# QKV bias as an extra weight row, rotation read from PSUM, and another order of loads and table splits in a two-layer windowed transformer

### What is the reference?

```python
# layer 0
h = layer_norm(x, ln1_g, ln1_b); windows of h
qkv = h @ w_qkv.T + b_qkv
q = [x1*cos - x2*sin, x2*cos + x1*sin]     # the same for k
out = softmax(q * hd**-0.5 @ k.T) @ v
x = x + gamma_1 * (out @ w_proj.T + b_proj)
x = x + gamma_2 * (gelu(layer_norm(x) @ w_fc1.T + b_fc1) @ w_fc2.T + b_fc2)
# layer 1
qkv = window(_ln(x, ln1_w, ln1_b)) @ qkv_w + qkv_b
attn = q * scale @ k.T
attn = attn + rel_h[..., :, None] + rel_w[..., None, :]   # q . Rh, q . Rw
x = x + softmax(attn) @ v @ proj_w + proj_b
x = x + gelu(_ln(x) @ fc1_w + fc1_b) @ fc2_w + fc2_b
```

### What does the change do?

The bias of q and k becomes the 65th row of the second weight block, against a row of ones in the activations (the v part of that row is zero). The tile of biased q and k and both broadcast bias loads are gone. DVE does the whole rotation, reading PSUM; GpSimd's part is gone. Layer 1's splits read PSUM too. The constants go first on ACT's queue, and SP waits for x before it queues the rest. GpSimd's converting DMAs go RW, WH, hot. GpSimd splits RW and PAD ahead of layer 1's fc1 weights, and DVE's part of PAD moves behind layer 0's `split_tokens`. Four dummy matmuls are added in the loading stage, and two before layer 0's QKV.

```diff
...
-WARM = {"load": (10, 0), "qkv": (0, 1), "stack": (8, 0), "second": (0, 0), "scores": (0, 6),
+WARM = {"load": (14, 0), "qkv": (2, 1), "stack": (8, 0), "second": (0, 0), "scores": (0, 6),
         "rel": (0, 0), "first": (0, 0), "maxima": (2, 1), "rows": (1, 1), "next_maxima": (0, 0), "first_exp": (0, 0),
...
         pad_limit, pad_score, key_scale = (consts[:, AT["pad"].start + k:AT["pad"].start + k + 1] for k in range(3))
-        WQ0, WQ1 = each("WQ0", [P, 3 * C]), each("WQ1", [C1, 3 * C])
-        b_qkv = each("b_qkv", [P, 3 * C])
+        WQ0, WQ1 = each("WQ0", [P, 3 * C]), each("WQ1", [C1 + 1, 3 * C])
         WP = each("WP", [P, 2, C])
...
         XL = each("XL", [P, NT], dt=F32R)
-        QK = each("QK", [P, 2, 2 * C])
         QS, KS = sb("QS", [P, 2, NH, ST], F32R), sb("KS", [P, 2, NH, ST], F32R)
...
-        loads = ("x", "consts", "wq0", "wq1", "bq0", "bq1", "wp0", "wp1", "wf0", "wf1", "w20", "w21", "bias0", "bias1",
+        loads = ("x", "consts", "wq0", "wq1", "wp0", "wp1", "wf0", "wf1", "w20", "w21", "bias0", "bias1",
                  "ones", "hot", "rw", "pad", "rh", "wh1")
...
         xh_act, xh_dve, xl_done = sem("xh_act"), sem("xh_dve"), sem("xl_done")
-        qk_mm, qk_done, v_mm, v_done = sem("qk_mm"), sem("qk_done"), sem("v_mm"), sem("v_done")
+        qk_mm, ones_row, v_mm, v_done = sem("qk_mm"), sem("ones_row"), sem("v_mm"), sem("v_done")
         cos_done, sin_done, rope_done = sem("cos_done"), sem("sin_done"), sem("rope_done")
...
+        def queries_keys(l, t, keys):
+
+            return heads((bank[QK_BANK[t]] if l else QKR[:, t, :])[:, C * keys:C * keys + C])
+
         def rel_parts(ap):
...
             load("x", X0[:], d["x"])
-            load("consts", consts[:], d["consts"])
+            sp.wait_ge(in_["x"], 16)
             load("ones", ONEf[:], d["one"])
...
                     load("wq1", WQ0[l][:], d["wqkv1"][0:P])
-                    load("wq1", WQ1[l][:], d["wqkv1"][P:C])
-                    load("bq1", b_qkv[l][:], d["bqkv1"].broadcast_to([P, 3 * C]))
+                    load("wq1", WQ1[l][:], d["wqkv1"][P:C + 1])
                     load("rw", RWf[:], d["rw"])
...
-            def queries_keys(l, t):
-                dve.wait_ge(qk_mm, 2 * l + t + 1)
-                if l == 0 and t == 0:
-                    dve.wait_ge(in_["bq0"], 16)
-                elif t == 0:
-                    dve.wait_ge(in_["bq1"], 16)
-                v.tensor_tensor(QK[l][:, t, :], bank[QK_BANK[t]][:, 0:2 * C], b_qkv[l][:, 0:2 * C], ALU.add)\
-                    .then_inc(qk_done, 1)
-
             def rotate(t):
-                dve.wait_ge(qk_done, t + 1)
-                v.tensor_tensor(heads(QKC[:, t, :]), heads(QK[0][:, t, :]),
-                                cos_t[:, t:t + 1, :].broadcast_to([P, 2 * NH, HD]), ALU.mult).then_inc(cos_done, 1)
-
-            def rotated(t):
+                n = HD // 2
+                dve.wait_ge(qk_mm, t + 1)
+                qk = heads(bank[QK_BANK[t]][:, 0:2 * C])
+                for k in range(2):
+                    v.tensor_tensor(heads(QKS[:, t, :])[:, :, n * k:n * k + n], qk[:, :, n - n * k:HD - n * k],
+                                    sin_t[:, t:t + 1, n * k:n * k + n].broadcast_to([P, 2 * NH, n]), ALU.mult)\
+                        .then_inc(sin_done, 1)
+                v.tensor_tensor(heads(QKC[:, t, :]), qk, cos_t[:, t:t + 1, :].broadcast_to([P, 2 * NH, HD]), ALU.mult)\
+                    .then_inc(cos_done, 1)
+                dve.wait_ge(sin_done, 2 * t + 2)
                 dve.wait_ge(cos_done, t + 1)
-                dve.wait_ge(sin_done, 2 * t + 2)
                 v.tensor_tensor(QKR[:, t, :], QKC[:, t, :], QKS[:, t, :], ALU.add).then_inc(rope_done, 1)
...
-                src = heads((QK[l] if l else QKR)[:, t, C * keys:C * keys + C])
-                dve.wait_ge(high[keys], 2 * l + t + 1)
+                src = queries_keys(l, t, keys)
+                dve.wait_ge(high[1 if l else keys], 2 * l + t + 1)
                 if keys:
...
             v.memset(half[:], -0.5)
+            for l in range(LAYERS):
+                last = v.memset(XG[2 * l][C1:C1 + 1, 1, :], 1.0)
+            last.then_inc(ones_row, 1)
             for l in range(LAYERS):
...
                         .then_inc(sine_signed, 1)
+                    dve.wait_ge(sine_signed, 1)
                 for t in range(2):
...
                     affine(l, 2 * l, 1, t, C1).then_inc(xg_dve, 1)
-                queries_keys(l, 0)
                 if l == 0:
                     rotate(0)
-                    queries_keys(l, 1)
-                    rotated(0)
                     rotate(1)
-                else:
-                    low_part(l, 0, 0)
-                    queries_keys(l, 1)
-                if l == 0:
-                    low_part(l, 0, 0)
-                    rotated(1)
+                low_part(l, 0, 0)
                 low_part(l, 0, 1)
...
                         padding_exp_sums()
-                if l == 0:
-                    padding_table_low()
                 normalise(l, 0)
...
                 split_tokens(l)
+                if l == 0:
+                    padding_table_low()
                 result(l)
...
-                src = heads((QK[l] if l else QKR)[:, t, C * keys:C * keys + C])
+                src = queries_keys(l, t, keys)
                 if keys == 0:
                     if l:
-                        act.wait_ge(qk_done, 2 * l + t + 1)
+                        act.wait_ge(qk_mm, 2 * l + t + 1)
                     else:
...
+            act.dma_start(consts[:], d["consts"]).then_inc(in_["consts"], 16)
             act.dma_start(WQ0[0][:], d["wqkv0"][0:P]).then_inc(in_["wq0"], 16)
-            act.dma_start(WQ1[0][:], d["wqkv0"][P:C]).then_inc(in_["wq0"], 16)
-            act.dma_start(b_qkv[0][:], d["bqkv0"].broadcast_to([P, 3 * C])).then_inc(in_["bq0"], 16)
+            act.dma_start(WQ1[0][:], d["wqkv0"][P:C + 1]).then_inc(in_["wq0"], 16)
             act.wait_ge(warm, 1)
...
-            def sine_half(t):
-
-                pool.wait_ge(qk_done, t + 1)
-                n = HD // 2
-                for k in range(2):
-                    g_.tensor_tensor(heads(QKS[:, t, :])[:, :, n * k:n * k + n],
-                                     heads(QK[0][:, t, :])[:, :, n - n * k:HD - n * k],
-                                     sin_t[:, t:t + 1, n * k:n * k + n].broadcast_to([P, 2 * NH, n]), ALU.mult)\
-                        .then_inc(sin_done, 1)
-
             def attention_bias(l):
...
-                pool.wait_ge(wf_split, LAYERS)
                 pool.wait_ge(in_["rw"], 16)
...
             pool.wait_ge(pads_set, 1)
-            g_.dma_start(KT[ST:P], d["hot"].unsqueeze(1).broadcast_to([P - ST, NH, NT])).then_inc(in_["hot"], 16)
             g_.dma_start(RW[0:ST, 0:2 * WS], d["rw"]).then_inc(in_["rh"], 16)
             g_.dma_start(WH[1][:], d["w11"]).then_inc(in_["wh1"], 16)
-            pool.wait_ge(sine_signed, 1)
-            sine_half(0)
-            sine_half(1)
+            g_.dma_start(KT[ST:P], d["hot"].unsqueeze(1).broadcast_to([P - ST, NH, NT])).then_inc(in_["hot"], 16)
+            pool.wait_ge(rope_done, 1)
             scale_projection()
...
             pool.wait_ge(down_scaled, 1)
+            split_tables()
             split_fc1(1)
-            split_tables()
             inverse_deviation(1)
...
                 mm(o, XG[2 * l][:, 0, tok], WQ0[l][:, cols], start=True, stop=False)
-                return mm(o, XG[2 * l][0:C1, 1, tok], WQ1[l][:, cols], start=False, stop=True)
+                return mm(o, XG[2 * l][0:C1 + 1, 1, tok], WQ1[l][:, cols], start=False, stop=True)
...
                 pe.wait_ge(in_[f"wq{l}"], 2 * 16)
+                pe.wait_ge(ones_row, 1)
                 for t in range(2):
...
                         if k in QK_BANK:
-                            pe.wait_ge(qk_done, 2 * l + QK_BANK.index(k) + 1)
+                            pe.wait_ge(low[1], 2 * l + QK_BANK.index(k) + 1)
                         for m in range(2):
...
                     elif k in QK_BANK:
-                        pe.wait_ge(qk_done, 2 + QK_BANK.index(k) + 1)
+                        pe.wait_ge(low[1], 2 + QK_BANK.index(k) + 1)
                     at, n = rel_block(b)
...
                     elif l == 0:
-                        pe.wait_ge(qk_done, 2)
+                        pe.wait_ge(low[1], 2)
                     keys = NT if t else NM
...
             scales = [bproj, bfc2]
-        arrays[f"wqkv{l}"] = wqkv
-        arrays[f"bqkv{l}"] = bqkv[None]
+        arrays[f"wqkv{l}"] = np.concatenate([wqkv, np.concatenate([bqkv[0:2 * C], np.zeros(C, np.float32)])[None]])
         arrays[f"wproj{l}"] = np.stack([wproj[0:P], np.concatenate([wproj[P:C], wproj[P:C]])], 1)
```

### Where does the old version spend its time?

How to read it: one execution, slowest core, us unless ns; L and a number is a source line. 1 busy time by engine, 2 the same in 40 slices (tenths; PEclk the granted TensorE clock), 3 DMA queues, 4 the chain that set the end, 5 groups by cost and what they waited for, 6 DMA issues and landing times.

```text
span 128.7 us, 2035 instructions; the slowest of 8 cores (123.0 to 128.7 us)
## 1 busy us (share of the span) xinstructions
PE 112.1 (87%) x778; PEld 90.5 (70%) x778; DVE 63.6 (49%) x160; ACT 49.1 (38%) x103; POOL 43.1 (33%) x59
## 2 busy tenths in 40 slices
PE   6769999597996069978998999999999998997992
PEld 6633497475983029857995488988979975784991
DVE  5352399989600143473046489645387422557002
ACT  0070035424775005025362277530132866504530
POOL 8097499998039800060006000000022220123000
PEclk9999999999999955999999999755556999999999
DMA  3999999999610000000000000000000000000001
GB/s 96 222 104 132 265 317 274 278 262 291 257 78 0 0 8 0 0 0 0 5 0 0 3 0 0 5 0 0 0 0 5 3 0 0 0 5 0 0 0 61
DMA packets 3849, 8.59 MB, mean 67 GB/s; under 512 B 384, under 2 KB 2048, under 8 KB 3840
## 3 DMA queue, kind: packets, MB, share of 16 engines
q1 hardware_dynamic: 2464, 5.93, 17.6%
q0 software_dynamic: 1008, 1.80, 5.7%
q10 hardware_dynamic: 368, 0.74, 4.0%
HBM read 8.27 MB, written 0.20 MB: 66 GB/s over the span
## 4 chain that ended last, share of the span: by engine, by line
PE 51%; DMA 16%; SPq 11%; DVE 8%; POOL 6%; issue 4%; POOLq 0%; ACT 0%; DVEq 0%
DMA W<-in_w 16%; SPq L279 11%; PE bank L1031 6%; PE bank L1020 5%; PE bank L1038 5%; PE bank L916 4%; PE bank L873 3%; PE bank L871 3%; PE bank L818 3%; PE bank L946 3%; PE bank L1004 2%; PE bank L817 2%; PE bank L947 2%; PE bank L846 2%; PE bank L965 2%
## 5 line engine op out<-in xcount | busy, mean ns | idle before, releaser
L1038 PE MATMUL bank<-ones 128*128 128x128 f32 x158 | 27.3, 321 | 1.0 <-DVE ones L475 1.0
L1038 PEld LDWEIGHTS bank<-ones 128*128 128x128 f32 x158 | 24.3, 230 | 3.6 <-issue 2.5
L405 DVE TENSOR_REDUCE smax<-bank 128x2 f32<-128x392 f32 (+1 forms) x24 | 13.9, 620 | 3.8 <-PE bank L916 3.6
L600 ACT ACTIVATE PT<-bank 128x452 f32<-128x452 f32 x24 | 12.6, 548 | 6.5 <-PE bank L947 6.0
L668 POOL TENSOR_TENSOR rstd<-veps,half 128x1 f32<-128x1 f32 x8 | 4.3, 552 | 29.1 <-DVE veps L318 29.1
L947 PE MATMUL bank<-mT,ONE 128*128 128x196 f32 (+1 forms) x48 | 12.7, 285 | 0.0
L947 PEld LDWEIGHTS bank<-mT,ONE 128*128 128x128 f32 x48 | 9.6, 200 | 0.0
L545 ACT ACTIVATE XG<-bank,consts 128x128 f32<-128x128 f32 (+1 forms) x8 | 3.7, 456 | 15.1 <-PE bank L812 15.1
L1031 PE MATMUL bank<-W,GT 128*128 128x192 f32 x48 | 9.1, 325 | 0.0
L709 POOL TENSOR_TENSOR WL<-W,WH 128x768 fp32r<-128x768 f32 x4 | 7.2, 1820 | 5.6 <-DMA W<-in_w 5.5
L539 ACT ACTIVATE QT<-bank 64x512 fp32r<-64x512 f32 (+4 forms) x13 | 6.9, 555 | 5.6 <-PE bank L873 3.6
(11 more groups left out here) (123 smaller groups left out, 226.4 us busy)
## 6 DMA issues: line engine op xcount, KB each, us to landing
W<-in_w SPq DMA_DIRECT2D x2, 768.0 KB, 18.2
W<-in_w SPq DMA_DIRECT2D x2, 576.0 KB, 19.7
bias<-in_bias SPq DMA_DIRECT2D x2, 384.0 KB, 16.4
KT<-in_hot POOLq DMA_DIRECT2D x1, 768.0 KB, 21.1
WH<-in_w POOLq DMA_DIRECT2D x1, 768.0 KB, 23.8
WP<-in_wproj SPq DMA_DIRECT2D x2, 192.0 KB, 14.8
WQ<-in_wqkv ACTq DMA_DIRECT2D x1, 288.0 KB, 4.6
b_qkv<-in_bqkv ACTq DMA_DIRECT2D x1, 288.0 KB, 10.1
```

The costliest lines, as they stand in the source:

```text
L405: v.tensor_reduce(smax[t][l][:, i // 2, ODD * (i % 2):ODD * (i % 2) + 2], bank[S_BANKS[u % 3]][:, 0:2 * keys].rearrange("p (h k) -> p h k" ...
L600: a.activation(PT[:, h, :], bank[ST_BANKS[h % len(ST_BANKS)]][:, 0:SROW], ACT.Exp).then_inc(p_exp, 1)
L1038: mm(bank[k][:, 0:P], ones[:], ones[:], start=True, stop=True)
```

### What were the times without the change?

| | us |
|---|---|
| time, median of 3 runs (lowest to highest) | 130.85 (129.89 to 134.75) |
| the profiled execution's own time | 130.86 |
| its span on the slowest core, core 3 | 128.7 (mean granted clock 0.907) |
| span of core 2 | 126.4 (mean granted clock 0.838) |
| span of core 7, the shortest | 123.0 |
| core 3, TensorE busy | 112.1 (87%) |
| core 3, DVE, ACT, GpSimd busy | 63.6, 49.1, 43.1 |
| DVE's wait for GpSimd's PAD, cores 0 to 7 | 8.2, 10.7, 1.5, 10.2, 11.5, 3.7, 7.8, 5.5 |
| TensorE's wait behind it for DVE's ON, cores 0, 1, 3, 4, 6, 7 | 3.4, 5.9, 5.5, 6.7, 3.1, 0.9 (none listed on cores 2 and 5) |

### What was expected?

TensorE's chain bounds the slowest core, except at the PAD wait. Core 3 gains 5.5 + 1 + 2.5 + 0.3 = 9.3 us, to 121.5; core 2 reaches 123.6; time is 2.2 above span. Predicted 123.5 us, range 119.5 to 127.

### What happened to the run time?

New time over old: 0.904, so faster.

The changed kernel takes 118.23 us (median of 4 runs, 117.01 to 120.35); the kernel before, timed beside it, 131.43 us. The ratio is 0.904, with a 95% interval of 0.887 to 0.921. The profiled execution took 117.01 us, and its slowest core is now core 5.

A forecast was written before the change was run, and what follows sets the result against it.

The forecast's parts named there:

- the hole: End of layer 0's attention: TensorE idles 5.5 us while DVE waits 10.2 us for PAD; all 5.5 us off core 3.
- The sum for core 3: Core 3's whole span: PAD wait, clock behind it, start and layer 1's bias together give 9.3 us, leaving 121.5.
- The start: Layer 0's QKV and second tile's rotation, with dummy matmuls: 2.5 us gained as a whole.
- the hole with its clock: End of layer 0's attention on core 3: 5.5 us of wait, plus 1 us back of about 1.7 lost to clock.
- The new risk that was named: Layer 0's second norm: late fc1 work on GpSimd delays it 1 to 2 us; at worst 129.5 us (slower: chance 0.02).
- the rotation: Second tile at the start, 15.2 to 19.0 us: from PSUM on DVE alone it takes 1.9 us, so 1.9 less.
- TensorE's speed in QKV: Layer 0's QKV matmuls at half speed, 1.62 us against 0.81; more dummies may raise it earlier but cost 0.9 us.
- The bias row: Layer 1: the bias gone, counted at 0.3 us.
- The slowest core: Core 2, 126.4 us span, clock 0.838, loses nothing at PAD: gains 2.8 us, to 123.6; slowest span 119 to 124.

### Why the prediction got the direction and the hole right, and the size wrong

The forecast was 123.5 us, with 119.5 to 127 as its range; 118.2 lies below it.

**The main cause.** The change removes two delays that lie in a row in layer 0: a slow start (rotation shared by DVE and GpSimd, bias copy, slow QKV, late constants), and a hole at the end of the attention, where DVE waited for a table of layer 1. As long as the hole is there it hides most of what the start gains, since its end hardly moves: with the table's work put back alone, core 3 began its scores 6.8 us sooner than before the change, but had the table only 1.8 us sooner. That kernel took 127.1 us; with the rotation, the splits and the bias put back instead, it was 126.9 us; with both parts changed, 118.2 us. Against 130 to 131.4 us before, either part alone gains 3 to 4 us, and both gain 13. In the mean of the cores, the last addition came 13.6 us sooner: 5.8 us from the start, 5.2 between the first scores and the first residual addition, and 2.6 behind it.

**The sum for core 3, too small.** The forecast added up 9.3 us for core 3; its span fell by 16.8 us, from 128.7 to 111.9. The start gave 5.8 where 2.5 was counted, the hole with its clock 7.3 where 6.5 was counted, the score stages 1.1 and all that lies behind the first residual addition 2.6 where 0.3 was counted.

**The hole, right.** The forecast took DVE's wait for PAD off the path, 5.5 us on core 3, and about 1 us of clock behind it. On core 3 the time between the first and the second transpose of layer 0's outputs fell from 9.3 to 3.6 us, which is 5.6 us, and the stages from there to the residual addition from 7.5 to 5.8 us, which is 1.7: their granted clock was 0.66 of full speed before and is 1.00. That is the upper level, 2.4 GHz, throughout after the change, and for most of the time the lower one, 1.2 GHz, before it; the engine had stood idle for 5.5 us ahead of it. The new risk that was named, late fc1 weights holding up the second norm, didn't come: on core 3 GpSimd was done with them at 37.2 us and waited 3.8 us for the norm.

**The start, mis-sized.** It was counted at 2.5 us, 1.9 of it for the rotation; it gave 5.8 us in the mean of the cores. This is the step that failed most: the rotation was costed from its own instructions. What it held up was TensorE: with the old rotation and splits kept and all else changed (bias row too), TensorE stood 5.0 us on core 3 ahead of the transposes of the stacks, six transposes took 1.51 us behind that instead of 0.85, and the first scores began at 22.8 us in the mean in place of 18.2, where the kernel before has 24.0. So the rotation was worth 4.6 us there, and all else at the start 1.2 by itself. The sum of the rotation took 3.27 us beside GpSimd's sine products and scaling, where it takes 0.56 us with GpSimd idle. The Trainium skill, page "SBUF — State Buffer", section "Who interferes with whom", says that a DVE instruction with two SBUF inputs contends with a GpSimd instruction that reads SBUF; the trace agrees, with that 3.27 against 0.56 us. A product that reads q and k from PSUM has one SBUF input. On core 0 of the changed kernel GpSimd does compute beside the second tile's rotation: the product keeps its 0.55 us, and the sum, whose two inputs lie in SBUF, takes 1.40.

```profile
10.82 1.02 POOL L698 TENSOR_TENSOR WP<-WP,bias 128x384 f32<-128x384 f32 x1
11.17 0.55 DVE L340 TENSOR_TENSOR PT<-bank,consts 128x384 f32<-128x384 f32 x1
11.80 1.00 POOL L699 TENSOR_TENSOR bias<-bias 128x384 f32<-128x384 f32 x1
11.82 1.40 DVE L344 TENSOR_TENSOR PT<-PT 128x384 f32<-128x384 f32 x1
```

**TensorE's speed in QKV, right as a row and wrong as a cause.** The QKV matmuls of layer 0 did go from 1.62 to between 0.81 and 0.88 us a pair on core 3. But on cores 4 and 6 they had run at 0.9 before, and the first scores came at 23.3 and 24.9 us there all the same: the copy with the bias waited for the bias's load (4.0 and 5.5 us), and the shared rotation stood behind it. Nor were the added dummies alone the reason for the speed: without them six cores of eight kept it, with them and the old order of loads seven did, and with neither, in the kernel before, two.

**The bias row, mis-sized.** It was counted at 0.3 us for one addition less; taking the bias back out of the weights on top of the old rotation cost 4.2 us in the median (2.7 between the lowest runs) and 2.1 us in the mean of the cores' ends. At the start the row gained nothing in the mean: with the old rotation the first scores came at 22.1 us with the loaded bias and at 22.8 us with the row. But the load held single cores: with it back, core 2 waited 3.0 us for it and then ran at a low clock. The sure gain lies behind the first residual addition of layer 0: from there to the end the cores took 73.0 us in the mean with 64 rows, and 70.7 with 65 and nothing else changed. The matmuls themselves keep their 0.81 us; what the 65th row removes is a hold between them. Weight loads of layer 1's QKV on core 3 before the change, and after:

```profile
70.87 0.29 PEld L818 LDWEIGHTS bank<-WQ,XG 64*128 64x128 f32 x2 [0.55 <-issue]
...
71.71 0.30 PEld L817 LDWEIGHTS bank<-WQ,XG 128*128 128x128 f32 x2 [0.55 <-issue]
```
```profile
56.23 0.52 PEld L797 LDWEIGHTS bank<-WQ,XG 65*128 65x128 f32 x2
56.88 0.51 PEld L796 LDWEIGHTS bank<-WQ,XG 128*128 128x128 f32 x2
```

Before, every change between a block of 128 rows and one of 64 in these loads held the next weight load 0.55 us, and a pair came every 0.84 us (70.87 to 71.71). With 65 rows the loads slip in beside the matmuls and a pair comes every 0.65 us (56.23 to 56.88). Layer 1's loads of this kind were held for 2.5 to 3.0 us in sum on every core of the two kernels with 64 rows, the one before and the one with the loaded bias and the old rotation; with 65 rows they were never held, with the old rotation or the new. The Trainium skill, page "TensorEngine Tiling (Array Packing)", section "Key Properties", says that changing the tiling mode drains TensorE; its section "Available Configurations" lists tiles of 64 rows as configurations apart from the one of 128 rows. The trace agrees, with 0.55 us a switch against none. From the first residual addition of layer 0 to the end the cores took 72.9 us in the mean before the change and 70.3 after it.

**The slowest core, wrong.** Core 2 had no hole, so the forecast left it 2.8 us to gain: a span of 123.6 us, which with 2.2 us on top is a time of 125.8. The 123.5 us of the forecast is no sum; it was set between that and the 121.5 us for core 3. Its span fell by 12.6 us, from 126.4 to 113.8. Two parts make up most of it: its first scores came 5.3 us sooner (24.3 to 19.0), and the score stages behind them, to the last maximum, took 8.7 us instead of 13.7. These are core 2's rows for that stretch, before the change and after: length, busy time of TensorE, its weight loads, DVE, ACT and GpSimd, granted clock, DMA share, GB/s.

```profile
24.30:38.00 13.70, 13.53 (x64) 11.59 (x65) 9.02 (x15) 3.61 (x10) 13.46 (x7) 0.63 0.51 142
```
```profile
19.00:27.70 8.70, 8.52 (x64) 8.04 (x65) 7.98 (x15) 3.52 (x10) 8.52 (x5) 1.00 1.21 293
```

The low stretch was mostly at 1.2 GHz. Core 2 had it again when PAD's work was moved alone (0.63, 13.7 us) and when rotation, splits and bias were put back (0.59, 13.8 us), but it is not bound to that core: core 7 had it too in the first of these, and core 4 in the second. Nor does a slow start bring it on by itself. Core 0 of the kernel before had its QKV at the same half speed and its first scores at the same 24.3 us, and went through the score stages at 1.00. With the bias row no core of a profiled run had so long a stretch. Shorter ones are still there, and the slowest core after the change has one. Core 0 before, and core 5 after:

```profile
24.30:34.80 10.50, 9.31 (x65) 7.89 (x66) 9.92 (x16) 3.69 (x10) 7.96 (x4) 1.00 0.99 284
```
```profile
18.57:29.57 11.00, 10.10 (x64) 9.58 (x65) 10.15 (x15) 3.63 (x10) 10.73 (x7) 0.84 1.20 289
```

What brings these stretches on was not isolated. The forecast said that core 2 might not stay that slow, but its sum kept the low clock as a property of that core, and that is what failed: it moved between cores and kernels.

### What carries over to other kernels?

When two delays lie in a row and the second ends at a nearly fixed moment (a late load and what is done with it), neither can be valued alone: sum what lies ahead of the fixed moment, and see what remains when it is taken away too. Price an operation on a shared engine by what the next engine stands idle for it and by the clock behind that, not by its own length; read it in an operation that overlaps no neighbour and in one that does. Work for a later layer belongs behind, in every stream, all that the present layer waits for.

### What had not been expected of the hardware

- Between blocks of 128 rows, matmuls with 65 rows cost less than with 64: a pair every 0.65 us against 0.84, at the same clock, for one more row.
- On core 3 before the change the granted clock reads 1.00 from 8 to 15 us, yet the QKV pairs took 1.62 us, twice their later length. The length of a known matmul showed the half speed where the granted clock did not.
- A DVE sum of 0.56 us, both inputs in SBUF, took 1.40 and up to 3.27 us beside GpSimd instructions that read SBUF; a product with one input in PSUM kept its 0.55 us beside them.
- All cores run the same program, but a stretch at half clock in layer 0's scores came on some and not on others; in the profiled runs the slowest was core 3 before, core 5 after, and core 2, 3, 4 or 7 in the others.
